# One barrier between stages in place of two, and the first attention's part loads split

## The diff under test

At the end of a stage, the semaphores are no longer cleared and the second barrier is gone; the list is kept, and GpSimd clears it when the next stage opens its block (the last list at the end of the program). One part load of the first attention was six transfers, five of them from a source that is repeated three times within the transfer. It is now sixteen transfers without repetition: three for the query parts, nine for the key parts, three for the turned query parts, and the unchanged one for the turned key parts.

```diff
--- before.py
+++ after.py
@@ -45,6 +45,7 @@
 
 class Stage:
 
+    over = []
 
     def __init__(self, nc, name):
         self.nc, self.name, self.ctx, self.sems = nc, name, ExitStack(), []
@@ -55,8 +56,7 @@
 
     def __exit__(self, *a):
         self.ctx.__exit__(*a)
-        self.nc.clear_and_free_semaphores(self.sems)
-        self.nc.all_engine_barrier()
+        Stage.over = self.sems
 
     def sb(self, name, shape, dt=F32):
         return self.ctx.enter_context(self.nc.sbuf_tensor(f"{self.name}_{name}", shape, dt))
@@ -75,6 +75,9 @@
         return self.sems[-1]
 
     def block(self):
+        if Stage.over:
+            self.nc.clear_and_free_semaphores(Stage.over)
+            Stage.over = []
         return self.ctx.enter_context(self.nc.Block())
 
 
@@ -679,24 +682,21 @@
     def load(self, sp, Q, K, it, g, sem):
 
         heads = slice(it * 4, it * 4 + 4)
-
-        def repeated(rows):
-            return rows.rearrange("r h t -> r (h t)").rearrange("(o r) n -> o r n", o=1).to_broadcast([PARTS, rows.shape[0], 4 * WW])
-
-
-
-        sp.dma_start(Q[0:QC, it, g, :, :], repeated(self.q[g].rearrange("b (d h) t -> (b d) h t", h=H)[:, heads, :])).then_inc(sem, 16)
+        straight = self.q[g].rearrange("b (d h) t -> (b d) h t", h=H)[:, heads, :]
+        turned = self.qr[g].rearrange("b (d h) t -> (b d) h t", h=H)[:, heads, :]
+        n, r = PARTS * DH, PARTS * DR
         for a in range(PARTS):
-            n = PARTS * DH
-            sp.dma_start(K[a * n:(a + 1) * n, it, g, :, :],
-                         repeated(self.k[g, a].rearrange("(d h) t -> d h t", h=H)[:, heads, :])).then_inc(sem, 16)
-        sp.dma_start(Q[QC:QC + QR, it, g, :, :],
-                     repeated(self.qr[g].rearrange("b (d h) t -> (b d) h t", h=H)[:, heads, :])).then_inc(sem, 16)
+            sp.dma_start(Q[a * n:(a + 1) * n, it, g, :, :], straight).then_inc(sem, 16)
+            for b in range(PARTS):
+                at = a * n + b * DH
+                sp.dma_start(K[at:at + DH, it, g, :, :],
+                             self.k[g, a].rearrange("(d h) t -> d h t", h=H)[:, heads, :]).then_inc(sem, 16)
+            sp.dma_start(Q[QC + a * r:QC + (a + 1) * r, it, g, :, :], turned).then_inc(sem, 16)
         sp.dma_start(K[QC:QC + QR, it, g, :, :], self.kr[g].rearrange("a (r j) t -> (a r) j t", j=4)).then_inc(sem, 16)
 
 
 STORES_A = 4
-LOADS_A = 1 + PARTS + 2
+LOADS_A = 2 * PARTS + PAIRS + 1
 
 
 def project_a(nc, name, XnT, C, s_tables, GWT, RW, scratch, parts, Vs, Q, K, s_sent, s_load):
@@ -2719,6 +2719,7 @@
                         experts(nc, f"moe{n - 1}", X, XnT, C, EX, gates, routes, ahead=ahead)
 
                 delta_rule(nc, f"delta{n}", X, XnT, C, W, I['L1_ffn_scale'], EX, gates, experts_in_front)
+        nc.clear_and_free_semaphores(Stage.over)
 
 
 def kernel(**inputs):
```

## The program it belongs to

```python
x = L0_attn_a_x
x = x + _L0_attn_a_ref(_layernorm(x, axis=-1), L0_attn_a_W_DQ, ...)
x = x + _L0_ffn_ref(_layernorm(x, axis=-1), ...)
x = x + _L0_attn_b_ref(_layernorm(x, axis=-1), ...)
x = x + _L0_ffn_ref(_layernorm(x, axis=-1), ...)
x = x + _L1_attn_a_ref(_layernorm(x, axis=-1), ...)
x = x + _L1_ffn_ref(_layernorm(x, axis=-1), ...)
x = x + _L1_attn_b_ref(_layernorm(x, axis=-1), ...)
x = x + _L1_ffn_ref(_layernorm(x, axis=-1), ...)

def _L0_attn_a_ref(x, W_DQ, W_UQ, W_QR, W_DKV, W_UK, W_UV, W_KR, W_O):
    ...
    Q = jnp.concatenate([Qc, Qr], axis=-1)      # 16 heads, 8 + 4 columns
    K = jnp.concatenate([Kc, Kr], axis=-1)
    scores = jnp.einsum('bhqd,bhkd->bhqk', Q, K)
    scores = jnp.clip(scores, -80.0, 80.0)
    scores = jnp.where(causal, scores, -jnp.inf)
    weights = jax.nn.softmax(scores / jnp.sqrt(jnp.float32(d_qk)), axis=-1)
    attn = jnp.einsum('bhqk,bhkd->bhqd', weights, V)
    ...
    return attn @ W_O
```

## Baseline

| | |
|---|---|
| time, median of 3 | 615.18 us (614.07 to 618.06) |
| the profiled execution's own time | 613.26 us |
| its span, slowest core (core 0) | 611.2 us |
| spans of the 8 cores | 596.4 to 611.2 us |
| TensorE busy | 500.4 us (82%) |
| VectorE busy | 355.3 us (58%) |
| ScalarE busy | 298.4 us (49%) |
| GpSimd busy | 103.5 us (17%) |
| granted TensorE clock, by core | 0.82 to 0.863 |

### Its profile

How to read it: one execution, slowest core, us unless ns; L and a number is a source line. 1 busy time by engine, 2 the same in 40 slices (tenths; PEclk the granted TensorE clock), 3 DMA queues, 4 the chain that set the end, 5 groups by cost and what they waited for, 6 DMA issues and landing times. The chain is left out here.

```text
span 611.2 us, 9294 instructions; the slowest of 8 cores (596.4 to 611.2 us)
## 1 busy us (share of the span) xinstructions
PE 500.4 (82%) x3319; PEld 291.7 (48%) x3319; DVE 355.3 (58%) x857; ACT 298.4 (49%) x511; POOL 103.5 (17%) x124
## 2 busy tenths in 40 slices
PE   4603989998797299999998978798999758978796
PEld 2302443453453144434433363555677537966475
DVE  3802657784434288987885062565788746433486
ACT  3513768885434115446666863434235553533442
POOL 3340000000002100000000000011666544021165
PEclk9855778888687659979999996876999977977699
DMA  7432222100000532110000000001000000000000
GB/s 192 106 113 81 88 88 87 68 2 4 7 0 22 131 66 71 36 36 1 3 2 2 1 5 4 3 1 40 1 2 1 1 1 0 1 1 1 2 0 18
DMA packets 17325, 19.68 MB, mean 32 GB/s; under 512 B 3712, under 2 KB 15168, under 8 KB 17024
## 3 DMA queue, kind: packets, MB, share of 16 engines
q1 hardware_dynamic: 15824, 17.92, 10.4%
q10 hardware_dynamic: 1456, 1.16, 0.8%
HBM read 15.53 MB, written 3.31 MB: 31 GB/s over the span
## 5 line engine op out<-in xcount | busy, mean ns | idle before, releaser
L962 ACT ACTIVATE attn0s_Pr<-attn0s_scores 128x1024 f32<-128x1024 f32 x72 | 69.3, 1023 | 39.5 <-PE attn0s_scores L896 39.5
L1395 PE MATMUL attn2s_rows<-attn_K,attn_Q 72*128 72x512 bf16 (+3 forms) x192 | 58.7, 369 | 13.0 <-DMA attn_Q<-attn_q 11.4
L896 PE MATMUL attn0s_scores<-attn_Q,attn_K 108*128 108x128 bf16 (+3 forms) x288 | 46.5, 319 | 26.5 <-DMA attn_K<-attn_kr 26.5
L1478 ACT ACTIVATE attn2s_Pr<-attn2s_scores 128x1024 f32<-128x1024 f32 (+1 forms) x48 | 41.2, 884 | 52.1 <-PE attn2s_scores L1417 36.9
L1519 DVE TENSOR_REDUCE attn2s_near<-attn2s_rows 128x1 f32<-128x384 f32 (+3 forms) x88 | 51.9, 637 | 24.2 <-PE attn2s_rows L1401 23.3
L2004 POOL TENSOR_TENSOR X<-X,moe_part 128x512 f32<-128x512 f32 x44 | 55.9, 1269 | 48.0 <-DVE X L1958 30.4
L1844 PEld LDWEIGHTS moe_y<-experts_w2T,moe_glu 128*128 128x128 f32 x384 | 50.4, 193 | 22.1 <-issue 20.6
L1835 PE MATMUL moe_h<-XnT,experts_w1T 128*128 128x512 f32 x96 | 53.5, 650 | 4.3 <-PEq L59 4.3
L980 DVE TENSOR_SCALAR attn0s_Pr<-attn0s_Pr 128x1024 f32<-128x1024 f32 x56 | 38.5, 693 | 27.2 <-ACT attn0s_Pr L962 26.8
L1904 ACT ACTIVATE moe_glu<-moe_limited 128x512 f32<-128x512 f32 x48 | 30.2, 630 | 46.2 <-DVE moe_limited L1928 46.2
L1844 PE MATMUL moe_y<-experts_w2T,moe_glu 128*128 128x128 f32 x384 | 50.8, 277 | 0.0
(11 more groups left out here) (371 smaller groups left out, 865.2 us busy)
## 6 DMA issues: line engine op xcount, KB each, us to landing
attn_Q<-attn_q SPq DMA_DIRECT2D x8, 288.0 KB
attn_K<-attn_k SPq DMA_DIRECT2D x24, 96.0 KB
attn_Q<-attn_q SPq DMA_DIRECT2D x6, 384.0 KB
experts_raw<-in_L_ffn_mlp_w_dram SPq DMA_DIRECT2D x4, 512.0 KB
attn_Q<-attn_qr SPq DMA_DIRECT2D x8, 144.0 KB
attn_K<-attn_kr SPq DMA_DIRECT2D x8, 144.0 KB
c_tables<-const_tables_dram SPq DMA_DIRECT2D x1, 897.5 KB, 10.1
attn0w_tab<-const_turn_dram SPq DMA_DIRECT2D x1, 896.0 KB, 7.5
```

The source lines that it names most:

```text
L896: mm = pe.matmul(scores[:, half(n, j // 2), j % 2, at:at + w], K[:, it, kb // TW, j, kb % TW * P:(kb % TW + 1) * P], Q[:, it, q0 // WW, j, ...
L962: act.activation(Pr[:, n % NPR, 2 * h:2 * h + 2, :], scores[:, half(n, h), :, :], ACT.Exp, scale=scale).then_inc(s_exp, 1)
L1395: mm = pe.matmul(bank[:, at:at + n], Q[0:QC, half, it, j, qb % TW * P:(qb % TW + 1) * P], K[0:QC, k0:k0 + n], start=(at == 0), stop=not di ...
L1478: act.activation(Pr[:, slot(n), 2 * h:2 * h + 2, 0:w], scores[:, h, :, 0:w], ACT.Exp, bias=C["far"][:, 1:2] if unseen else 0.0, scale=scal ...
```

## Measured

The kernel now needs 5.3% less time.

The changed kernel took 581.85 us (median of 4, 581.35 to 583.37), the kernel before 615.32 us on the same chip: a ratio of 0.947, 95% interval 0.9438 to 0.9502, or 33.5 us less. In its profiled execution (583.37 us) the slowest core's span is 581.5 us, before 611.2; TensorE was busy for 488.4 us in place of 500.4, VectorE 353.1 for 355.3, ScalarE 298.3 for 298.4. Every engine has the same work as before; the time came out of waits, and out of a higher granted clock in the first attention.

A forecast was written before the change was run, and what follows sets the result against it. The prediction took idle stage boundaries and TensorE's waits for part loads in the first attention, then SyncE's issue pace, as the bounds. 615 - 8 (boundaries) - 2 (loads) gave about 605 us, range 598 to 612.

The forecast's parts named there:

- nothing more is won from the second group of heads on: First attention, after the second group's loads: loads need 21 us a group, attention about 22, so no further gain.
- The start of the attention: First attention's start: split loads land sooner, second group's near 75 in place of 79.4; 2 us counted of possible 4.
- The barrier: Stage boundaries: removing the clear and one barrier saves half of 1.0 us, 0.5 us at each of 16, 8 us.
- The feared slowdown: First attention: at 0.9 us an issue, loads take 14.4 us, kernel about 629 us; chance of over 1% slower 0.09.

## Looking back

### Why the prediction was wrong

The forecast was 605 us, 10 less than before, with a range down to 598; the time was 581.85.

**The main cause.** Splitting the part loads of the first attention (the transfers that bring the query and key parts from DRAM into Q and K) spread them over more DMA engines; TensorE waits for them less at the start and not at all for the later groups. With the split loads alone a core's span fell from 600.2 to 580.7 us, with the single barrier alone to 590.1 us (medians of cores with a mean clock of 0.85 or more). When, with the single barrier, the sixteen unrepeated transfers were given sources with 3 or 2 outer rows for the straight parts (another order of the rows, so another result, but the same work), the DMA rate fell back to 86 GB/s and the span was 589.5 us, as with the old loads. Issuing was slower there too, 19.9 us for two loads, but TensorE's starts lay 21.2 us apart, as the transfers landed. In the DMA records three packets of 4 KB were under way for 73 to 79% of the time from 60 to 80 us before the change, and 6.3 to 10.8 on average after it. So the loads are worth 19.5 us, and the boundaries 10.

**The step that failed: that nothing more is won from the second group of heads on.** It rested on two paces, 22 us for a group of the attention, (146.4 - 79.4) / 3, and 21 us for the two split loads of a group, at 0.65 us an issue. Both were too long. Two later loads were issued in 14.8 us on the slowest core of the changed kernel (61.02 to 75.83), 0.46 us an issue. And 22 us was no pace that the attention keeps by itself. On core 7 of the kernel before, TensorE stood at the start of every later group until loads had landed (the second row is its weight loads):

```profile
78.82 1.89 PE L896 MATMUL attn0s_scores<-attn_Q,attn_K 108*128 108x128 bf16 x16 [3.83 <-DMA attn_K<-attn_kr]
...
99.44 0.90 PEld L896 LDWEIGHTS attn0s_scores<-attn_Q,attn_K 108*128 108x128 bf16 x16 [0.84 <-DMA attn_K<-attn_kr]
...
119.47 0.73 PE L896 MATMUL attn0s_scores<-attn_Q,attn_K 108*128 108x128 bf16 x10 [2.13 <-DMA attn_K<-attn_kr]
```

These starts are 20.6 and 20.0 us apart: two loads, each 10 us. On core 0, the slowest, the loads of the last two groups were just in time, because TensorE, at a clock of 0.81, was busy all the time and set a pace of 21.1 us. The windows from 100 to 120 us, core 7 first, then core 0 (stretch, length, the busy times of TensorE, its weight loads, VectorE, ScalarE and GpSimd, then the granted clock, the DMA share and GB/s):

```profile
100.00:120.00 20.00, 17.86 (x220) 8.31 (x218) 15.77 (x21) 17.48 (x19) 0.00 (x0) 1.00 0.20 78
```

```profile
100.00:120.00 20.00, 20.00 (x215) 9.01 (x212) 14.56 (x20) 16.51 (x18) 0.00 (x0) 0.81 0.21 81
```

With both lifted, the late loads and the low clock, groups follow each other after 17.8 us: the first clips of VectorE in groups two to four lie at 67.51, 85.34 and 103.16 us in the changed kernel, at 81.56, 103.53 and 124.65 before. From the second group's first clip to the stage's last copy it took 54.3 us in place of 64.9, so 10.6 us that the forecast had put at nothing. ScalarE now sets the pace: from 60 to 80 us it is busy for 19.34 of 20 us, and from 60 to 115 us it waits for TensorE for 0.7 us in all, before for 15.3 us from 80 to 146. The idle column of the slowest core did not show the limit of the loads, because the lower clock hid it.

**The start of the attention was right in kind and undersized, by about as much.** Split loads were to start the groups earlier, and did. The first scores came at 42.06 (forecast 41), those of the core's own half of the tokens at 49.25 (53, given without a working), and the second group began 14 us earlier where 4.4 had been worked out and 2 counted. The forecast put an issue at 0.65 us, from transfers with repeated sources at 0.74; the split ones took 0.48 (sixteen in 7.7 us, 37.84 to 45.52, where 10.4 were forecast). The loads for the second group then never made TensorE wait, although by the forecast they were what it waited for last.

**The barrier was right and a little small.** Of the 1.0 us between two stages half was to go, 0.5 us at each of 16 or 8 us. TensorE's waits at 13 boundaries fell by 9.0 us, 0.69 each, and with the barrier alone a core's span fell by 10.1 us.

**The feared slowdown did not come.** The way to end slower was that issuing the sixteen transfers of a load takes longer than the old load did. It needed 0.9 us for each issue, and no load of sixteen took more than 0.56 on any core of the profile.

**What stays open.** In the first attention of the profiled execution before, six of eight cores had a clock of 0.81, in that of the changed kernel none. The late loads alone do not bring it: with the single barrier and the old loads all eight cores had 1.00 there. Since the two halves measured alone give 29.6 us on cores with a mean clock of 0.85 or more, some 4 of the 33.5 us are left for it, by estimate; in the kernel before, from the first scores to the next stage, the six cores at 0.81 took 100.0 to 102.6 us and the two at 1.00 took 97.0 and 99.0. Why cores get it in one execution and not in another was not found.

### What to carry to other kernels

Look at the share of DMA engines that are busy while an engine waits for a load: here a quarter of them, with bytes still to come, went with transfers spread over three engines, and the place to look was the outermost dimension of the source, a repetition of three that had become the outermost one. Before a stage's pace is called its own, look at it on several cores, and ask whether the waits of the fastest core name another limit right under it. The second barrier and the clear between stages were paid in full here, 0.7 us at each boundary.

### What the runs showed of the hardware

A transfer's price of issue depends on the shape of its source: the sixteen transfers of a load with their rows in one stride took 6.3 us from the first issue to the next load's (36.79 to 43.13, core 4), the same sizes with most sources in two strides 9.95 us (39.85 to 49.80, the same core and chip). It differs by core too: in the changed kernel the last split load of the attention was issued in 5.6 to 5.7 us on cores 0, 2, 4 and 6 and in 7.3 to 7.4 us on cores 1, 3, 5 and 7. Once the transfers were spread, issuing set their rate: one load of 864 KB was issued every 7.4 us on core 1 of the changed kernel, or 120 GB/s, which is what its DMA moved from 60 to 80 us, with the DMA engines busy for 44%.

TensorE's granted clock has a third level beside 0.50 and 1.00 (1.2 and 2.4 GHz): 0.81, over long stretches, with the engine busy for 20.00 of 20 us on core 0 above. "TensorE: Matmul & The Clock Gate" in the Trainium skill, section "Seeing it yourself", ascribes 13/16 of the clock to a limit that takes a whole die. These runs differ, and they decide for this case: it came in pairs of cores. In the profiled execution before, from about 62 us on, cores 0 to 5 had 0.81 and cores 6 and 7, on the die of 4 and 5, had 1.00 outside the stretches after a wait; with one barrier alone only cores 6 and 7 had it, from the first expert stage on, which took 79.0 and 79.1 us there and 70.6 to 70.9 us on the other cores.
